# A six-layer decoder on one core: the mixtures split the next expert's weights one step of eight sooner, and the cross attentions copy the transposed sums ahead of the exponential, with what follows it one slot sooner

## The chip, the cores and the metric

The kernel runs as one program on one core of one Trainium2 chip. The metric is the device time of one execution in microseconds (us). The five engines are TensorE (PE; its weight loads are listed as PEld), VectorE (DVE), ScalarE (ACT), GpSimd (POOL) and SyncE (SP, which here only issues transfers).

## What is computed

A decoder block is applied twice to 16 sequences of 128 tokens with 256 features, in float32. Each of the six sublayers is added to the stream after a layer norm:

```
x = x + ssm(norm(x))            # a selective state space layer
x = x + cross_0(norm(x), ctx)   # 16 heads of 16, softmax over 128 keys
x = x + mixture_0(norm(x))      # 2 shared experts + 2 of 4 routed ones, width 1024
x = x + self(norm(x))           # 8 heads of 64
x = x + cross_1(norm(x), ctx)   # as cross_0, with a mask added to the scores
x = x + mixture_1(norm(x))      # 2 of 8 routed experts, then a layer norm
...
scores = jnp.einsum('bhqd,bhkd->bhqk', q, k) * scale      # cross attention
probs = jax.nn.softmax(scores, axis=-1)
out = jnp.einsum('bhqk,bhkd->bhqd', probs, v)
...
rh = jax.nn.relu(jnp.einsum('bsd,edf->bsef', x, rw1) + rb1)   # an expert
eo = jnp.einsum('bsef,efo->bseo', rh, rw2) + rb2
```

## The kernel before

The sublayers run one after another. In each, every engine has its own program written out by hand; the engines meet only in counting semaphores, and each engine executes strictly in its own order. Products of float32 matrices are made from three matmuls: every operand is split into a rounded "high" part (ACT copies it) and a "low" rest (DVE subtracts), and `product` (lines 87 to 89) multiplies low by high, high by low and high by high.

**The mixtures** (`mixture`, whose tiles the profile calls e_..., and `routed_experts`, called e_... too). Tokens are sorted into blocks of 256 rows, one expert to a block: 19 routed blocks in the first mixture, between five and before three blocks of 512 rows for the shared experts, and 23 blocks in the second. A block has 8 steps `f` (FT = 8), and `m = 8n + f` counts steps over all blocks `n`. In step `m`, PE multiplies one 128-wide slice of the first weights with the rows (tile e_u, "up"), and then, LAG = 3 steps late, slice `m - 3` of the hidden layer with the second weights (tile e_a, "down"). Between the two, ACT makes e_hid (relu) and, one step later, its high part e_hid_hi; DVE makes e_hid_lo. In steps 1 and 3 PE also transposes the rows of the next block (e_r), which ACT and DVE split in steps 2 and 4 (e_xnt_hi, e_xnt_lo). In step 3 DVE takes the finished block before (e_block_out, line 2253), and ACT sends it out.

The weights of the next block arrive by SP's transfers in e_raw (two buffers each in the second mixture, one each in the first). They are split in four quarters, two of W1 and two of W2: ACT's `weights_high` makes e_w_hi (lines 1540 and 2082) and DVE's `weights_low` makes e_w_lo (lines 1617 and 2209) and counts up `w_split`. In the program before, this is done in steps 4, 5, 6 and 7. The first up product of a block waits for the second quarter, its first down product for the fourth:

```python
if f == 0:
    pe.wait_ge(s["w_split"], 4 * n + 2)
```

SP waits for the same semaphore before it refills e_raw; in the first mixture it issues the first rows of the first routed block (e_block_in, line 1376) behind the W2 transfer of that block's expert in its queue.

**The cross attentions** (`cross_attention`, tiles x_...; x0 is the unmasked one, x1 the masked one). The work is cut into 64 slots `c`, four for a sequence (ROWS), eight for a unit of two sequences (US); a slot has four heads. In the step of slot `c`, PE makes the scores of `c` (x_s, line 973), transposes the exponentials of slot `c - 2` (x_t, line 983) and multiplies those of slot `c - 3` with the values (x_o, line 997). ACT copies x_t into x_probs_t (line 1089) and makes the exponential of slot `c` (line 1094), for which DVE has taken off the maximum (x0) or DVE has added the mask and found the maximum and POOL has taken it off (x1, line 898). After the four slots of a sequence, ACT copies the sums x_o to x_heads_t (GATHER, line 1082); x_o has one buffer, so PE's next x_o waits for that copy. PE turns them back (BACK, line 1008), DVE divides (SCALE, line 1195), PE transposes (HEADS_TURN, line 1016), ACT and DVE split (x_mixed_hi, line 1100; x_mixed_lo, line 1222), PE multiplies with the output weights (PROJECT, lines 87 to 89 on x_p), and DVE adds (ADD). Each has a lag in slots behind the first slot of its sequence. Work of the next unit lies in fixed places of the eight: transposes in step 3, projections of keys and queries in 5 and of values in 6 on PE, the copies of them in 3, 5, 6 and 7 on ACT and DVE.

Of the kernel before, what the change touches and what calls it, by code (L numbers as in the profile page):

```python
# [759 lines left out]
def cross_attention(core, w, name, masked):  # L760
# [10 lines left out]
    ROWS = SIDES // 2  # L771
# [5 lines left out]

    TURN, USE, GATHER, BACK, SCALE, HEADS_TURN, PROJECT, ADD = 2, 3, 7, 8, 9, 10, 11, 13
    BODY = 2 * US
# [3 lines left out]
    with ExitStack() as ctx:  # L783
# [64 lines left out]
        def at(k, c, lag):  # L848

            c = c - lag  # L850
            return k * BODY + c, k * 2 + c // US, k * 2 * UB + c // ROWS, 0 <= c < SLOTS

        def ends(c, lag):

            return (c - lag) % ROWS == 0 and 0 <= c - lag < SLOTS
# [5 lines left out]
        with nc.Block() as block:  # L861
# [175 lines left out]
            def _(ac):  # L1037
# [39 lines left out]
                def step(k, c):  # L1077
                    if ends(c, GATHER):
                        b = at(k, c, GATHER)[2]
                        ac.wait_ge(s["heads_ready"], 2 + ROWS * b + ROWS)  # L1080
                        ac.wait_ge(s["heads_back"], b + 1)
                        nc.scalar.activation(heads_t[:].rearrange("p r t -> p (r t)"), ps_o[:],
                                             ACT.Copy).then_inc(s["heads_copied"], 1)
                    n, _, _, there = at(k, c, TURN)
                    if there:

                        ac.wait_ge(s["probs_turned"], ROWS + n + 1)
                        ac.wait_ge(s["heads_ready"], n + 1)
                        nc.scalar.activation(probs_t[:, c % 2, :], ps_t[:],
                                             ACT.Copy).then_inc(s["probs_copied"], 1)  # L1090
                    n, t, _, there = at(k, c, 0)
                    if there:
# [151 lines left out]
def mixture(core, w, name, shared, routed):  # L1244
# [39 lines left out]
    with ExitStack() as ctx:  # L1284
# [62 lines left out]
        def changes(n):  # L1347

            return n + 1 < NB and weight_set(n + 1) != weight_set(n)
# [5 lines left out]
        with nc.Block() as block:  # L1355
# [175 lines left out]
            def _(ac):  # L1531
                nc.scalar.preload_act_table(ACT.Exp)

                def weights_high(q, part):

                    ac.wait_ge(s["w1_loaded"] if part < 2 else s["w2_loaded"], 32 * q + 32)
                    hi, whole = (w_1 if part < 2 else w_2)[q % 2][0][:], raw[part // 2][:]
                    a = part % 2
                    cut = slice(a * (hi.shape[1] // 2), (a + 1) * (hi.shape[1] // 2))
                    nc.scalar.activation(hi[:, cut], whole[:, cut], ACT.Copy).then_inc(s["w_high"], 1)  # L1540
# [15 lines left out]
                for m in range(STEPS + STORE_OUT - FT + 1):  # L1556
# [34 lines left out]
                    if m == 8:  # L1591
                        copy_logits(3)
                    if changes(n) and f >= 4:
                        weights_high(weight_set(n + 1), f - 4)
                    n2, late = divmod(m - STORE_OUT, FT)
# [6 lines left out]
            def _(dve):  # L1602
# [134 lines left out]
                for m in range(STEPS + FIRST_OUT - FT + 1):  # L1737
# [18 lines left out]
                    if m < STEPS:  # L1756
# [3 lines left out]
                                                hid_hi[:, m % RING, cols].bitcast(F32), ALU.subtract).then_inc(s["hid_low"], 1)  # L1760
                    if changes(n) and f >= 4:
                        weights_low(weight_set(n + 1), f - 4)
                    if m == SCORES + 1:
# [27 lines left out]
def routed_experts(core, w, name, out):  # L1791
# [15 lines left out]
    with ExitStack() as ctx:  # L1807
# [60 lines left out]
        with nc.Block() as block:  # L1868
# [182 lines left out]
            def _(ac):  # L2051
# [40 lines left out]
                for m in range(STEPS + STORE_OUT - FT + 1):  # L2092
# [9 lines left out]
                    if 0 <= m - 1 < STEPS:  # L2102
                        ac.wait_ge(s["hid_ready"], m)
                        if m - 1 >= RING:
                            ac.wait_ge(s["down_done"], m - RING)
                        nc.scalar.activation(hid_hi[:, (m - 1) % RING, :], hid[:, (m - 1) % HID, :],  # L2106
                                             ACT.Copy).then_inc(s["hid_high"], 1)
                    if f >= 4 and n + 1 < NB:
                        weights_high(n + 1, f - 4)
                    n2, late = divmod(m - STORE_OUT, FT)  # L2110
# [6 lines left out]
            def _(dve):  # L2117
# [120 lines left out]
                for m in range(STEPS + FIRST_OUT - FT + 1):  # L2238
# [3 lines left out]
                    if m < STEPS:  # L2242
                        dve.wait_ge(s["hid_high"], m + 1)
                        nc.vector.tensor_tensor(hid_lo[:, m % RING, :], hid[:, m % HID, :],  # L2244
                                                hid_hi[:, m % RING, :].bitcast(F32), ALU.subtract).then_inc(s["hid_low"], 1)
                    if f >= 4 and n + 1 < NB:
                        weights_low(n + 1, f - 4)
                    n2, late = divmod(m - FIRST_OUT, FT)
# [491 lines left out]
```

## Time and profile before

| | us |
|---|---|
| median of 3 runs | 2202.71 (2199.92 to 2202.73) |
| the profiled execution: its own time | 2201.66 |
| the profiled execution: span from first to last instruction | 2199.8 |
| busy in the span: PE | 1681.7 (76%) |
| busy in the span: DVE | 1566.5 (71%) |
| busy in the span: ACT | 1269.9 (58%) |
| busy in the span: POOL | 808.8 (37%) |
| mean granted TensorE clock | 0.887 |

The busy shares are means over stages with different limits, so they say little about one edit; what a wait costs is read in its own stage. By their instructions, x0 lies at 640 to 840 us of the span, the first mixture at 850 to 1315, x1 at 1540 to 1765 and the second mixture at 1766 to 2200. A timeline row gives start, duration, engine, line, operation and, in brackets, how long the engine had nothing to do before it and what ended that. An engine starts its next instruction a little before the end of the one before, when neither waits.

### The profile page before, as it was taken

The numbers are of one execution on the slowest core, as the hardware profiler recorded it, in microseconds if no ns is written. First come the engines' busy times: TensorE is split into PE (matmuls) and PEld (weight loads), VectorE is DVE, ScalarE is ACT, GpSimd is POOL, SyncE is SP. The second block draws the span as 40 slices with busy tenths as digits, with TensorE's granted clock in tenths as the row PEclk, the third lists the DMA queues.
The fourth block names the chain that finished last, engine by engine and source line by source line (L and its number), as shares of the span: only waits on it lengthen the run. The fifth ranks groups of instructions, "written<-read, shape, count | busy, mean of one in ns | idle before, by whom it ended". The sixth has DMA issues, their size and how long they took to land. (4 is left out here: it accounts for less than half of the span.)

```text
span 2199.8 us, 34289 instructions
## 1 busy us (share of the span) xinstructions
PE 1681.7 (76%) x12397; PEld 1496.6 (68%) x12397; DVE 1566.5 (71%) x2410; ACT 1269.9 (58%) x2420; POOL 808.8 (37%) x427
## 2 busy tenths in 40 slices
PE   5465748655669996989999988996888835999980
PEld 2355546455567775989999976775777725999970
DVE  3998989989957775447767565664877664677656
ACT  4576766856536664447888633332555515888860
POOL 2988887898710000240000153442333343000005
PEclk8786878776789998999999998997999967999995
DMA  5001000000010002035666329001000016666623
GB/s 180 29 30 39 30 29 29 30 29 29 20 39 11 10 6 85 25 103 197 213 223 217 114 87 319 0 0 40 11 11 10 1 60 239 221 211 208 221 92 107
DMA packets 91810, 195.70 MB, mean 89 GB/s; under 512 B 16848, under 2 KB 66640, under 8 KB 80016
## 3 DMA queue, kind: packets, MB, share of 16 engines
q1 hardware_dynamic: 73952, 165.86, 22.7%
q0 software_dynamic: 6144, 16.79, 2.4%
q10 hardware_dynamic: 11568, 11.14, 1.5%
q8 instruction: 87, 1.43, 0.3%
q14 instruction: 59, 0.48, 0.1%
HBM read 150.37 MB, written 43.38 MB: 88 GB/s over the span
## 5 line engine op out<-in xcount | busy, mean ns | idle before, releaser
L87 PE MATMUL e_u<-e_xnt_lo,e_w_hi 128*128 128x256 f32 (+1 forms) x800 | 255.6, 319 | 33.1 <-DVE e_w_lo L2209 14.6
L384 PE MATMUL m_ps_t<-ident,m_h 128*128 128x128 f32 x512 | 102.4, 366 | 214.5 <-DVE m_h L686 184.4
L88 PE MATMUL e_a<-e_w_hi,e_hid_lo 128*128 128x256 f32 x928 | 263.1, 283 | 0.0
L87 PE MATMUL e_a<-e_w_lo,e_hid_hi 128*128 128x256 f32 x928 | 263.0, 283 | 0.0
L89 PE MATMUL e_a<-e_w_hi,e_hid_hi 128*128 128x256 f32 x928 | 262.9, 283 | 0.0
L88 PE MATMUL e_u<-e_xnt_hi,e_w_lo 128*128 128x256 f32 (+1 forms) x800 | 242.6, 303 | 0.0
L89 PE MATMUL e_u<-e_xnt_hi,e_w_hi 128*128 128x256 f32 (+1 forms) x800 | 242.0, 302 | 0.0
L384 PEld LDWEIGHTS m_ps_t<-ident,m_h 128*128 128x128 f32 x512 | 81.7, 189 | 228.3 <-DVE m_h L686 197.1
L1759 DVE TENSOR_TENSOR e_hid_lo<-e_hid,e_hid_hi 128x256 fp32r<-128x256 f32 (+1 forms) x216 | 108.8, 504 | 173.8 <-ACT e_hid_hi L1575 171.6
L671 DVE RECIPROCAL m_quot<-m_quot 128x512 f32<-128x512 f32 x64 | 212.8, 3331 | 27.6 <-POOL m_quot L266 27.3
L1568 ACT ACTIVATE e_hid<-e_u,e_b 128x256 f32<-128x256 f32 (+1 forms) x216 | 116.0, 537 | 139.2 <-PE e_u L89 137.1
L87 PEld LDWEIGHTS e_u<-e_xnt_lo,e_w_hi 128*128 128x128 f32 x800 | 154.5, 193 | 45.5 <-DVE e_w_lo L2209 19.1
L87 PEld LDWEIGHTS e_a<-e_w_lo,e_hid_hi 128*128 128x128 f32 x928 | 178.3, 192 | 3.0 <-DVE e_hid_lo L1759 0.2
L88 PEld LDWEIGHTS e_a<-e_w_hi,e_hid_lo 128*128 128x128 f32 x928 | 178.4, 192 | 2.5
L89 PEld LDWEIGHTS e_a<-e_w_hi,e_hid_hi 128*128 128x128 f32 x928 | 178.4, 192 | 0.0
L560 ACT ACTIVATE m_ps_e<-m_delta,m_half_rate 128x512 f32<-128x512 f32 x128 | 83.3, 683 | 150.8 <-DVE m_h L686 150.7
L395 PEld LDWEIGHTS m_ps_y<-ident,m_ht 128*128 128x128 f32 x1024 | 161.8, 246 | 8.6 <-issue 8.5
L395 PE MATMUL m_ps_y<-ident,m_ht 128*128 128x128 f32 x1024 | 164.2, 329 | 0.0
L89 PEld LDWEIGHTS e_u<-e_xnt_hi,e_w_hi 128*128 128x128 f32 x800 | 154.2, 193 | 5.9
L88 PEld LDWEIGHTS e_u<-e_xnt_hi,e_w_lo 128*128 128x128 f32 x800 | 155.1, 194 | 2.9
L686 DVE TENSOR_TENSOR_SCAN m_h<-m_decay,m_ps_e 128x1024 f32<-128x1024 f32 x64 | 146.3, 2287 | 2.2
L295 POOL TENSOR_TENSOR m_wb<-m_den,m_quot 128x2048 f32<-128x2048 f32 x32 | 145.0, 4531 | 2.5
(391 smaller groups left out, 4755.8 us busy)
## 6 DMA issues: line engine op xcount, KB each, us to landing
e_raw<-in_e_W SPq DMA_DIRECT2D x90, 1024.0 KB, 4.8
m_b_all<-m_rows SPq DMA_DIRECT2D x32, 512.0 KB, 3.7
regions<-zeros SPq DMA_DIRECT2D x1, 16384.0 KB, 53.4
sorted_out<-e_block_out ACTq DMA_DIRECT2D x42, 256.0 KB, 2.2
e_block_in<-regions SPq DMA_DIRECT2D x23, 256.0 KB, 3.2
e_b<-in_e_b SPq DMA_DIRECT2D x45, 128.0 KB, 5.0
sorted_in<-zeros SPq DMA_DIRECT2D x1, 4864.0 KB, 18.3
e_block_in<-sorted_in SPq DMA_DIRECT2D x19, 256.0 KB, 5.4
```

Source lines behind the costliest of these rows:

```text
L87: nc.tensor.matmul(out, lh, rl, start=first, stop=False, skip_group_check=skip)
L88: nc.tensor.matmul(out, ll, rh, start=False, stop=False, skip_group_check=skip)
L89: return nc.tensor.matmul(out, lh, rh, start=False, stop=last, skip_group_check=skip)
L295: nc.gpsimd.tensor_tensor(wb[:, at].rearrange("p k c t -> p k (c t)"), den[:, at].rearrange("p k c t -> p k (c t)"), quot[:, at].rearrange ...
L384: last = nc.tensor.transpose(ps_t[:, b // 2, left:left + P], h[:, at, k, c, b * P:(b + 1) * P], ident[:])
L395: last = nc.tensor.matmul(ps_y[:, c, b * P:(b + 1) * P], ht[:, j % 2, b, c * P:(c + 1) * P], ident[:], start=(n == 0 and b == 0), stop=(n ...
L560: last = nc.scalar.activation(ps_e[:, c, :], delta[:, g % 2, c, :], ACT.Tanh, scale=half_rate[:, c, n:n + 1])
L671: nc.vector.reciprocal(quot[:, at, c, :], quot[:, at, c, :]).then_inc(s["half_inverted"], 1)
L686: nc.vector.tensor_tensor_scan(h[:, at, k].rearrange("p c t -> p (c t)"), a, e, 0.0, ALU.mult, ALU.add).then_inc(s["state_ready"], 1)
L1568: nc.scalar.activation(hid[:, m % HID, cols], ps_u[m % UP][:, cols], ACT.Relu, bias=b_1[:, weight_set(n) % 4, f:f + 1]).then_inc(s["hid_re ...
L1759: nc.vector.tensor_tensor(hid_lo[:, m % RING, cols], hid[:, m % HID, cols], hid_hi[:, m % RING, cols].bitcast(F32), ALU.subtract).then_inc ...
```

## The change

In both mixtures the four quarters of the next expert's weights are split in steps 3 to 6 in place of 4 to 7, on ACT and on DVE. In both cross attentions ACT, in its step, copies x_t first, then the sums x_o, then makes the exponential; and GATHER, BACK, SCALE, HEADS_TURN, PROJECT and ADD each come one slot sooner. The copy of the sums so stands in the same step as the last x_o product of the sequence.

```diff
-    TURN, USE, GATHER, BACK, SCALE, HEADS_TURN, PROJECT, ADD = 2, 3, 7, 8, 9, 10, 11, 13
+    TURN, USE, GATHER, BACK, SCALE, HEADS_TURN, PROJECT, ADD = 2, 3, 6, 7, 8, 9, 10, 12
...
                 def step(k, c):
+                    n, _, _, there = at(k, c, TURN)
+                    if there:
+
+                        ac.wait_ge(s["probs_turned"], ROWS + n + 1)
+                        ac.wait_ge(s["heads_ready"], n + 1)
+                        nc.scalar.activation(probs_t[:, c % 2, :], ps_t[:],
+                                             ACT.Copy).then_inc(s["probs_copied"], 1)
                     if ends(c, GATHER):
                         b = at(k, c, GATHER)[2]
                         ac.wait_ge(s["heads_ready"], 2 + ROWS * b + ROWS)
                         ac.wait_ge(s["heads_back"], b + 1)
                         nc.scalar.activation(heads_t[:].rearrange("p r t -> p (r t)"), ps_o[:],
                                              ACT.Copy).then_inc(s["heads_copied"], 1)
-                    n, _, _, there = at(k, c, TURN)
-                    if there:
-
-                        ac.wait_ge(s["probs_turned"], ROWS + n + 1)
-                        ac.wait_ge(s["heads_ready"], n + 1)
-                        nc.scalar.activation(probs_t[:, c % 2, :], ps_t[:],
-                                             ACT.Copy).then_inc(s["probs_copied"], 1)
...
-                    if changes(n) and f >= 4:
-                        weights_high(weight_set(n + 1), f - 4)
+                    if changes(n) and 3 <= f < 7:
+                        weights_high(weight_set(n + 1), f - 3)
...
-                    if changes(n) and f >= 4:
-                        weights_low(weight_set(n + 1), f - 4)
+                    if changes(n) and 3 <= f < 7:
+                        weights_low(weight_set(n + 1), f - 3)
...
-                    if f >= 4 and n + 1 < NB:
-                        weights_high(n + 1, f - 4)
+                    if 3 <= f < 7 and n + 1 < NB:
+                        weights_high(n + 1, f - 3)
...
-                    if f >= 4 and n + 1 < NB:
-                        weights_low(n + 1, f - 4)
+                    if 3 <= f < 7 and n + 1 < NB:
+                        weights_low(n + 1, f - 3)
```

On DVE in the second mixture, steps 2 to 5 of a block stood like this before (e1_ is the second mixture's prefix; the first row takes steps 1 and 2):

```order
L2244 TENSOR_TENSOR e1_hid_lo<-e1_hid,e1_hid_hi 128x256 x2
L2253 TENSOR_TENSOR e1_block_out<-e1_a3,e1_b_2 128x512
L2214 TENSOR_TENSOR e1_xnt_lo1<-e1_r,e1_xnt_hi1 128x256
L2244 TENSOR_TENSOR e1_hid_lo<-e1_hid,e1_hid_hi 128x256
L2209 TENSOR_TENSOR e1_w1_lo1<-e1_raw_11,e1_w1_hi1 128x1024
L2244 TENSOR_TENSOR e1_hid_lo<-e1_hid,e1_hid_hi 128x256
L2209 TENSOR_TENSOR e1_w1_lo1<-e1_raw_11,e1_w1_hi1 128x1024
```

and stand so now:

```order
L2244 TENSOR_TENSOR e1_hid_lo<-e1_hid,e1_hid_hi 128x256 x2
L2209 TENSOR_TENSOR e1_w1_lo1<-e1_raw_11,e1_w1_hi1 128x1024
L2253 TENSOR_TENSOR e1_block_out<-e1_a3,e1_b_2 128x512
L2214 TENSOR_TENSOR e1_xnt_lo1<-e1_r,e1_xnt_hi1 128x256
L2244 TENSOR_TENSOR e1_hid_lo<-e1_hid,e1_hid_hi 128x256
L2209 TENSOR_TENSOR e1_w1_lo1<-e1_raw_11,e1_w1_hi1 128x1024
```

The first quarter has moved ahead of the block's output, which now lies between the two W1 quarters together with the split of the rows; the second quarter comes one e_hid_lo sooner.

On ACT in x1, steps 6 and 7 of a unit stood like this before (x1_q1_... are the even heads' queries of the next unit):

```order
L1089 ACTIVATE x1_probs_t<-x1_t 128x512
L1094 ACTIVATE x1_shifted<-x1_shifted 128x512
L1098 REGISTER_ALU
L1100 ACTIVATE x1_mixed_hi<-x1_p 128x256
L1069 ACTIVATE x1_q1_0<-x1_q_all,x1_side 128x512
L1069 ACTIVATE x1_q1_2<-x1_q_all,x1_side 128x512
L1080 ISA
L1082 ACTIVATE x1_heads_t<-x1_o 128x512
L1087 REGISTER_ALU
L1089 ACTIVATE x1_probs_t<-x1_t 128x512
L1094 ACTIVATE x1_shifted<-x1_shifted 128x512
```

and stand so now (the copy of x_t is line 1083 here and the copy of the sums line 1089):

```order
L1083 ACTIVATE x1_probs_t<-x1_t 128x512
L1087 ISA
L1089 ACTIVATE x1_heads_t<-x1_o 128x512
L1094 ACTIVATE x1_shifted<-x1_shifted 128x512
L1069 ACTIVATE x1_q1_0<-x1_q_all,x1_side 128x512
L1069 ACTIVATE x1_q1_2<-x1_q_all,x1_side 128x512
L1081 REGISTER_ALU
L1083 ACTIVATE x1_probs_t<-x1_t 128x512
L1094 ACTIVATE x1_shifted<-x1_shifted 128x512
```

The copy of the sums has moved from behind the exponential, x_mixed_hi and two query copies to ahead of all of them; x_mixed_hi has left this step for the one before.

## Rows read from the trace of the kernel before

**Rows 1.** Busy time by engine in a stretch; the last three: granted clock, DMA share, GB/s.
```profile
1850.40:2120.80 270.40, 256.44 (x2104) 252.18 (x2103) 191.76 (x317) 220.04 (x464) 0.00 (x0) 1.00 0.61 205
1570.00:1745.00 175.00, 153.04 (x1460) 132.73 (x1460) 133.64 (x253) 96.84 (x180) 63.12 (x58) 0.96 0.03 8
```

**Rows 2.** Who waited for line 2209, second mixture: us, times.
```profile
  PE e_u L87: 14.6, 22
```

**Rows 3.** Who waited for line 1617, first mixture: us, times.
```profile
  PE e_u L87: 12.9, 19
```

**Rows 4.** Timeline at a block's end, second mixture: ACT, DVE, then PE.
```profile
1922.40 0.41 ACT L2106 ACTIVATE e_hid_hi<-e_hid 128x256 fp32r<-128x256 f32 x1
1922.97 0.39 ACT L2086 ACTIVATE e_xnt_hi<-e_r 128x256 fp32r<-128x256 f32 x1 [0.15 <-PE e_r L2016]
...
1924.06 0.41 ACT L2106 ACTIVATE e_hid_hi<-e_hid 128x256 fp32r<-128x256 f32 x1
1924.37 1.05 ACT L2082 ACTIVATE e_w_hi<-e_raw 128x1024 fp32r<-128x1024 f32 x1
...
1924.84 0.68 DVE L2253 TENSOR_TENSOR e_block_out<-e_a,e_b 128x512 f32<-128x512 f32 x1
1925.44 0.41 DVE L2214 TENSOR_TENSOR e_xnt_lo<-e_r,e_xnt_hi 128x256 fp32r<-128x256 f32 x1
1926.11 0.43 DVE L2244 TENSOR_TENSOR e_hid_lo<-e_hid,e_hid_hi 128x256 fp32r<-128x256 f32 x1 [0.26 <-ACT e_hid_hi L2106]
...
1928.08 1.22 DVE L2209 TENSOR_TENSOR e_w_lo<-e_raw,e_w_hi 128x1024 fp32r<-128x1024 f32 x1
...
1928.28 0.28 PE L88 MATMUL e_a<-e_w_hi,e_hid_lo 128*128 128x256 f32 x1
1928.40 0.28 PE L89 MATMUL e_a<-e_w_hi,e_hid_hi 128*128 128x256 f32 x1
1929.35 0.39 PE L87 MATMUL e_u<-e_xnt_lo,e_w_hi 128*128 128x256 f32 x1 [0.67 <-DVE e_w_lo L2209]
```

**Rows 5.** Timeline at the first routed block, first mixture: SP's issues, then PE.
```profile
964.48 0.33 SPq L1362 DMA_DIRECT2D e_raw<-in_e_W  x1
...
965.95 0.90 SPq L1376 DMA_DIRECT2D e_block_in<-sorted_in  x2
...
971.15 0.69 PE L1447 MATMUL e_r<-ident,e_block_in 128*128 128x128 f32 x2 [5.56 <-DMA e_block_in<-sorted_in]
```

**Rows 6.** The page's DMA issues, second mixture's rows: KB each, us to landing.
```profile
e_block_in<-regions SPq DMA_DIRECT2D x23, 256.0 KB, 3.2
```

**Rows 7.** PE's waits in x0, 660 to 830 us: total us, times, longest.
```profile
PE x_p L87 <- DVE x_mixed_lo L1222: 7.1, 13, 0.7
PE x_o L997 <- ACT x_heads_t L1082: 7.0, 14, 0.8
```

**Rows 8.** The same in x1, 1570 to 1745 us.
```profile
PE x_o L997 <- ACT x_heads_t L1082: 22.0, 13, 1.9
```

**Rows 9.** Timeline of step 7 of a unit in x1: PE, ACT, DVE, POOL.
```profile
1646.50 1.05 PE L973 MATMUL x_s<-x_k,x_q 128*128 128x128 f32 x8
1647.39 0.60 PE L983 MATMUL x_t<-ident,x_shifted 128*128 128x128 f32 x4
1649.51 0.43 PE L997 MATMUL x_o<-x_probs_t,x_v 128*32 128x128 f32 x8 [1.52 <-ACT x_heads_t L1082]
...
1647.65 1.32 ACT L1069 ACTIVATE x_q<-x_q_all,x_side 128x512 f32<-128x512 f32 x2
1648.88 0.58 ACT L1082 ACTIVATE x_heads_t<-x_o 128x512 f32<-128x512 f32 x1
...
1649.00 0.41 DVE L1222 TENSOR_TENSOR x_mixed_lo<-x_p,x_mixed_hi 128x256 fp32r<-128x256 f32 x1
...
1649.16 1.04 POOL L898 TENSOR_TENSOR x_shifted<-x_masked_s,x_top 128x512 f32<-128x512 f32 x1 [2.34 <-DVE x_top L1212]
```

**Rows 10.** Timeline, x1, step 3 of a unit: PE's first instruction after a wait.
```profile
1632.41 0.51 PE L997 MATMUL x_o<-x_probs_t,x_v 128*32 128x128 f32 x8 [1.86 <-ACT x_heads_t L1082]
```

## The prediction, as put on record before the changed kernel ran

> **What bounds the kernel now.** I read the page first, then busy time and clock by stage, then PE's waits in each stage that the change touches, then the timeline around the longest of these waits. By stage the picture is plain [rows 1]: in 270.4 us of the second mixture PE is busy for 256.4, ACT for 220.0 and DVE for 191.8, at full clock, with a DMA share of 0.61. PE bounds it, and what can be won is PE's waiting. Nearly all of that is one wait: the first up product of a block waits for the second quarter of its weights, 22 times and 14.6 us in the second mixture [rows 2], 19 times and 12.9 us in the first [rows 3]. That makes 41 block changes.
>
> In the cross attentions PE leads too. It waits for two things there: the copy of the sums on ACT, because x_o has one buffer, and x_mixed_lo on DVE, ahead of the output projection. In x0 the two take 7.0 and 7.1 us in 170 [rows 7]; in x1 the first takes 22.0 us in 175, up to 1.9 at a time [rows 8]. x1 also loses clock: its mean grant is 0.96 [rows 1], where 1.00 is the level of 2.4 GHz and 0.50 that of 1.2 GHz. So 0.04 x 175 x 2 = 14 us passed at 1.2 GHz, and half of that, 7 us, is lost. PE's first instruction behind a wait of 1.86 us [rows 10] lasts 0.51 us, against 0.43 for the same behind a wait of 1.52 [rows 9].
>
> **The mixtures, part by part.** No work is added or taken away. The cost of a block change today [rows 4]: PE's last matmul of a block starts at 1928.40, matmuls follow each other at 0.12 (1928.28, 1928.40), so it could go on at 1928.52; it goes on at 1929.35, 0.05 after the second quarter ends (1928.08 + 1.22 = 1929.30), and its first matmul takes 0.39 for 0.28. That is 0.83 + 0.11 = 0.94 us.
>
> Now the second quarter's new time, walked through on the same rows. An ACT instruction starts 0.10 before the end of the one ahead (1924.06 + 0.41 to 1924.37), a DVE one 0.08 (1924.84 + 0.68 to 1925.44). On ACT, e_w_hi follows the e_hid_hi of 1922.40, at 1922.71. It takes 1.05, e_xnt_hi 0.39 and e_hid about 0.47, each less 0.10, so the next e_hid_hi starts at 1924.32, 0.26 later than before (1924.06). DVE's e_hid_lo moves with it, and the first e_w_lo can start where e_block_out did, at 1924.84 + 0.26 = 1925.10. Behind it: e_block_out at 1926.24 (+ 1.14), e_xnt_lo at 1926.84 (+ 0.60), e_hid_lo at 1927.18 (+ 0.34), second e_w_lo at 1927.53 (+ 0.35), which ends at 1928.75. Before, it was 1929.30. **A full step (12 matmuls, 1.4 us) earlier in the program buys only 0.55 us**, since e_block_out and e_xnt_lo now lie between the two quarters, where they lay ahead of both. PE goes on at about 1928.80 in place of 1929.35, and a wait of about 0.28 stays. I take 41 x 0.55 = 22.6 us.
>
> The bounds: if nothing lay between, the whole 0.94 would go, 38.5 us. If ACT overlapped nothing, the e_hid_hi would start at 1924.72, 0.66 later than before, and only 0.15 would be left: 6 us. The two overlaps are read on these very instructions, so I stay near the middle.
>
> What covers the moved work: e_hid_lo of step 4 must be there when PE starts its down product. It ends at 1927.18 + 0.43 = 1927.61; that product has six matmuls, the last at 1928.40, so it starts at 1927.80. The margin is 0.19 us. The refills of e_raw are released by the same quarters, so they move with them; from refill to use stays a block less 5 steps as before.
>
> One transfer order changes in the first mixture [rows 5]. SP issues the W2 refill at 964.48, when the last quarter is split, and the first routed rows at 965.95, behind it in one queue. They arrive at 971.15, after 5.2 us, and PE stands for 5.56 us. In the second mixture the same 256 KB take 3.2 us [rows 6]. The refill now goes out a step of a 512-row block sooner, 2 x 12 x 0.12 = 2.9 us, and is mostly through when the rows are issued. I take 5.2 - 3.2 = 2.0 us; the bounds are 0 and 2.9. The Trainium skill (Trainium Kernel Development and Optimization, Key Constraints) speaks against it: transfers from SP, ACT and POOL all run on the same 16 DMA engines and interleave. By that the refill would now share them with POOL's last scattered rows, whose landing lets SP issue, and the sum would be 2.0 us smaller.
>
> **The cross attentions, part by part.** The copy of the sums stood behind the exponential, and in x1 behind POOL. [Rows 9] show it: even queries at 1647.65 for 1.32, the sums' copy at 1648.88, PE at 1649.51. Now it follows the copy of x_t, whose input PE finishes just before the sums, so PE's next x_o finds it done. These waits go: 16 sequences x 0.5 (7.0 / 14) = 8 us in x0 and 16 x 1.7 (22.0 / 13) = 27 us in x1.
>
> But the wait for x_mixed_lo stood in the same PE step behind them and was partly covered. DVE does x_mixed_lo only after the maximum of its step, so it ends 2.91 us after the scores started (1649.00 + 0.41 - 1646.50) [rows 9]. PE has scores (0.89), transposes (0.53) and x_o (0.36) until it asks for it, 1.8 us. So about 1.1 us stay, 16 times, in each attention. In x0 that is 17.6 against 16 x 1.05 = 16.8 now (7.0 / 14 + 7.1 / 13): plus 1 us.
>
> In x1 a second wait opens, once a unit. Slot 7's exponential cannot start before 1649.16 + 1.04 + 0.05 = 1650.25; then come that (0.55), two query copies (1.25) and the copy of x_t (0.60), until 1652.65. PE, without the old stop, needs that buffer after 3 score products (2.67), 2 transposes (1.06), 2 x_o (0.72) and the turning back (0.49), at 1646.50 + 4.94 = 1651.44. So it waits 1.2 us, 8 times, 9.6 us. x_mixed_hi of that sequence stands behind the next late exponential, which adds 0 to 0.5 to the projection's wait, 8 times, 4 us at most. Together x1 has 17.6 + 9.6 + 4 = 31 us of waits for 27: plus 4 to 5 us, I take 5. The bounds are minus 9 (no second wait) and plus 8.
>
> The clock: no single wait is then as long as 1.86. I take half of the 7 us back, 3.5, between 0 and 7. The Trainium skill (TensorE: Matmul & The Clock Gate, Part 1) has the gate follow how busy the array was lately, not one wait. By that nothing would come back here, since PE's waits in x1 sum to more than before, and the sum would be 3.5 us higher.
>
> **The sum**, against the profiled execution's own 2201.66 us (span 2199.8, 1.9 around it): - 22.6 - 2.0 + 1 + 5 - 3.5 = - 22.1, so 2179.6. The median of the runs stands 1.05 above that execution: 2180.6, rounded 2181.
>
> **The rivals.**
> 1. The block change goes entirely (0.12). It needs DVE to fit e_block_out and e_xnt_lo elsewhere, or quicker than the rows say. Then 38.5 for 22.6: 2165 us. Against it: e_block_out is in program order between the quarters.
> 2. The cross attentions gain what they were relieved of (0.05): minus 35 of waits, minus 7 of clock, and the mixtures' 24.6: about 2136. It needs x_mixed_lo to be early, which the DVE row denies.
> 3. The clock in x1 falls in every unit (0.13), since two waits of over 1 us now lie within 6 us. Eight falls, one a unit, at twice today's loss (my estimate) cost 14 us for 7: plus 7 for minus 3.5, and with the upper bound of the waits 2181 + 10 + 3 = 2194.
> 4. The mixtures' wait only changes its name (0.05): the quarter is there, but e_hid_lo behind it comes late and PE's down product stands. Then about 2202.
> 5. Slower (0.05), one mechanism: DVE falls behind in steps 3 and 4, and e_hid_lo misses its margin of 0.19. It decides once e_hid_lo is 0.19 + 0.55 = 0.74 late; 1.0 us late would cost 41 x (0.81 - 0.55) = 11 us over before: 2214. For it speaks that DVE gets 1.14 more in step 3; against it that step 7 becomes empty and DVE is idle for 29% of the stage.
>
> **How the numbers follow.** The forecast as summed has 0.60, with its own range of 2172 to 2190. The range 2168 to 2194 takes in rival 3 and part of 1. A measurement of this kernel tells 0.2%, 4.4 us, from no change. Faster: 0.60 + 0.12 + 0.05 + 0.13 = 0.90; same, rival 4: 0.05; slower, rival 5: 0.05.
>
> **What would show it.** In the second mixture block changes come every 12.3 us for 12.9 (the 270.4 us are 21 blocks), PE still waits for e_w_lo 22 times, about 0.1 to 0.3 us, and e_block_out stands between the quarters. In the first mixture the wait for the first rows is about 3.6 us. In both attentions x_o waits for x_heads_t nowhere, x_p waits for x_mixed_lo 16 times at 1.1 or more, and in x1 x_t waits for x_probs_t. I am wrong if the block period is above 12.6 or below 12.1, or if the attentions together move by more than 10 us.

## The result, and the profile after

The changed kernel takes 2174.89 us (median of 4 runs, 2171.91 to 2175.8) beside 2201.32 us for the kernel before (4 runs, 2198.39 to 2202.73): a ratio of 0.9876, with a 95% interval of 0.9862 to 0.9889; the medians are 26.4 us apart. The profiled execution took 2175.8 us, its span is 2174.0, and the mean granted clock is 0.887 as before. The forecast was 2181, the range 2168 to 2194.

First, where the 25.8 us between the two spans lie. I took the first and the last start of one instruction of each stage (e_hid in the mixtures, ACT's relu; x_masked_s in x1), for which the view of one tile gives a row. These are the rows of the changed kernel, with shortest, median and longest duration in ns and first and last start in us:

```profile
L1568 ACT ACTIVATE e_hid<-e_u,e_b x216: 457/476/714, 860.6 to 1294.9; 128x256 f32<-128x256 f32 x76, 128x512 f32<-128x512 f32 x32
L1209 DVE TENSOR_TENSOR x_masked_s<-x_s,x_mask x64: 673/691/693, 1537.7 to 1739.5; 128x512 f32<-128x512 f32 x64
L2100 ACT ACTIVATE e_hid<-e_u,e_b x184: 458/475/480, 1828.2 to 2107.3; 128x256 f32<-128x256 f32 x184
```

and these are the same of the kernel before:

```profile
L1568 ACT ACTIVATE e_hid<-e_u,e_b x216: 462/475/714, 861.1 to 1304.8; 128x256 f32<-128x256 f32 x76, 128x512 f32<-128x512 f32 x32
L1209 DVE TENSOR_TENSOR x_masked_s<-x_s,x_mask x64: 672/691/693, 1547.8 to 1751.3; 128x512 f32<-128x512 f32 x64
L2100 ACT ACTIVATE e_hid<-e_u,e_b x184: 462/475/476, 1840.7 to 2133.4; 128x256 f32<-128x256 f32 x184
```

| stretch | before | after | difference |
|---|---|---|---|
| start to the first mixture's first e_hid (x0 lies in it) | 861.1 | 860.6 | -0.5 |
| first mixture, first to last e_hid | 443.7 | 434.3 | -9.4 |
| to x1's first x_masked_s (self attention) | 243.0 | 242.8 | -0.2 |
| x1, to the second mixture's first e_hid | 292.9 | 290.5 | -2.4 |
| second mixture, first to last e_hid | 292.7 | 279.1 | -13.6 |
| to the end of the span | 66.4 | 66.7 | +0.3 |

So 23 of the 25.8 us are the mixtures' and 3 at most the attentions'. The attentions' share is smaller still. x0 takes 197.6 us from its first exponential to its last x_stream (846.24) in both kernels, so the 0.5 lies outside it. x1 takes 1.4 us less from its first x_masked_s to its last x_stream (1764.2 before, 1752.7 after). The other 1.0 of its row lies between there and the second mixture's first e_hid, where nothing was changed; over the kernels of this document that stretch takes 75.1 to 77.3 us.

**The block change.** Busy time and clock over 21 blocks of the second mixture, the same columns as in [rows 1]. The stretch is 257.6 us where it was 270.4, for the same work; PE is now busy for all but 1.3 of it:

```profile
1838.10:2095.70 257.60, 256.29 (x2105) 252.24 (x2104) 185.45 (x315) 216.72 (x463) 0.00 (x0) 1.00 0.63 215
```

Who waited for the second mixture's e_w_lo, to be read beside [rows 2]. The 14.6 us of PE are gone from the list; what is left is put down to the weight load, 21 times 0.27 (before, the weight load had a row of its own beside PE's: 19.1 us, 22 times):

```profile
  PEld e_u L87: 5.6, 21
```

The timeline at a block's end, ACT, DVE, then PE, as in [rows 4]:

```profile
1918.41 1.05 ACT L2082 ACTIVATE e_w_hi<-e_raw 128x1024 fp32r<-128x1024 f32 x1
...
1919.98 0.42 ACT L2106 ACTIVATE e_hid_hi<-e_hid 128x256 fp32r<-128x256 f32 x1
...
1920.78 1.22 DVE L2209 TENSOR_TENSOR e_w_lo<-e_raw,e_w_hi 128x1024 fp32r<-128x1024 f32 x1
1921.91 0.69 DVE L2253 TENSOR_TENSOR e_block_out<-e_a,e_b 128x512 f32<-128x512 f32 x1
1922.51 0.42 DVE L2214 TENSOR_TENSOR e_xnt_lo<-e_r,e_xnt_hi 128x256 fp32r<-128x256 f32 x1
1922.84 0.42 DVE L2244 TENSOR_TENSOR e_hid_lo<-e_hid,e_hid_hi 128x256 fp32r<-128x256 f32 x1
1923.18 1.22 DVE L2209 TENSOR_TENSOR e_w_lo<-e_raw,e_w_hi 128x1024 fp32r<-128x1024 f32 x1
...
1923.51 0.28 PE L87 MATMUL e_a<-e_w_lo,e_hid_hi 128*128 128x256 f32 x1
...
1924.11 0.28 PE L89 MATMUL e_a<-e_w_hi,e_hid_hi 128*128 128x256 f32 x1
1924.45 0.39 PE L87 MATMUL e_u<-e_xnt_lo,e_w_hi 128*128 128x256 f32 x1
```

e_block_out and e_xnt_lo stand between the two quarters. The second quarter ends at 1924.40 and PE goes on at 1924.45, as before 0.05 behind it. PE's pause is 0.34 from start to start, 0.22 over the 0.12 at which matmuls follow each other, and no bracket stands behind the row: each matmul is listed as 0.28 long, so a pause of this size is hidden under the modelled end of the one before. A short pause of PE has to be read from the starts. By them it is 0.34 or 0.35 at 21 block changes, where it was 0.94 or 0.95 at 22.

**The first routed rows** of the first mixture, beside [rows 5], SP's issues, then PE:

```profile
961.47 0.33 SPq L1362 DMA_DIRECT2D e_raw<-in_e_W  x1
...
969.98 0.90 SPq L1376 DMA_DIRECT2D e_block_in<-sorted_in  x2
...
972.76 0.69 PE L1447 MATMUL e_r<-ident,e_block_in 128*128 128x128 f32 x2 [7.36 <-DMA e_block_in<-sorted_in]
```

The W2 refill goes out 3.0 us sooner, as the change says. The rows go out 4.0 us later and land 2.8 us behind their issue; PE waits 7.36 us for 5.56.

**The attentions.** PE's waits in x0 (660 to 830 us) and, in the last two rows, in x1 (1560 to 1735 us), beside [rows 7, 8]; total us, times, longest:

```profile
PE x_p L87 <- DVE x_mixed_lo L1222: 14.1, 13, 1.2
...
PE x_p L87 <- DVE x_mixed_lo L1222: 15.2, 13, 1.4
PE x_t L983 <- ACT x_probs_t L1083: 8.0, 7, 1.4
```

The wait for the copied sums is gone from both. x_mixed_lo took its place. In x0, 14.1 us stand against 7.1 + 7.0 before, and in x1, 23.2 against 22.0. The clock is whole in this stretch now:

```profile
1560.00:1735.00 175.00, 151.57 (x1482) 128.26 (x1482) 136.31 (x259) 96.07 (x183) 63.58 (x59) 1.00 0.03 8
```

### The profile page after: what moved, and what is told of

Same layout as the page of the kernel before. It is cut to its first block and busy times, and to the rows that moved or that the text cites. A ratio compares the mean times of both kernels' runs of the same rounds, so it can differ in the third digit from the quotient of the medians.

```text
span 2174.0 us, 34289 instructions
## 1 busy us (share of the span) xinstructions
PE 1678.0 (77%) x12397; PEld 1489.4 (69%) x12397; DVE 1553.7 (71%) x2410; ACT 1258.1 (58%) x2420; POOL 808.1 (37%) x427
## 5 line engine op out<-in xcount | busy, mean ns | idle before, releaser
L88 PE MATMUL e_u<-e_xnt_hi,e_w_lo 128*128 128x256 f32 (+1 forms) x800 | 242.8, 303 | 0.0
L671 DVE RECIPROCAL m_quot<-m_quot 128x512 f32<-128x512 f32 x64 | 212.8, 3332 | 27.5 <-POOL m_quot L266 27.3
```

The costliest lines, as they stand in the source:

```text
L88: nc.tensor.matmul(out, ll, rh, start=False, stop=False, skip_group_check=skip)
L671: nc.vector.reciprocal(quot[:, at, c, :], quot[:, at, c, :]).then_inc(s["half_inverted"], 1)
```

## The experiments

All are compared with the kernel before, which ran on the same chip beside them (medians of 2199.4 to 2201.6 us; 2201.32 for the changed kernel's own group). A difference of 2 us between runs of different groups can lie in the groups.

| run | median us | ratio to before, 95% interval |
|---|---|---|
| mixtures only | 2177.42 | 0.9901 (0.9886 to 0.9915) |
| attentions only | 2200.11 | 0.9998 (0.9989 to 1.0006) |
| ACT's order and sums' copy only, old lags behind | 2173.80 | 0.9879 (0.9864 to 0.9893) |
| a slot between x_mixed_lo and projection | 2141.06 | 0.9728 (0.9716 to 0.9741) |
| e_block_out two steps later, second mixture | 2171.20 | 0.9862 (0.9844 to 0.9880) |
| quarters in steps 2 to 5 | 2165.92 | 0.9836 (0.9822 to 0.9849) |
| first rows ahead of the W2 refill | 2169.54 | 0.9861 (0.9846 to 0.9876) |
| slot, quarters 2 to 5, rows first | 2129.95 | 0.9679 (0.9666 to 0.9692) |
| slot, outputs later in both, rows first | 2130.95 | 0.9675 (0.9662 to 0.9688) |
| the same, with ACT's query copies spread | 2133.68 | 0.9689 (0.9676 to 0.9702) |
| best setting of each stage | 2125.04 | 0.9649 (0.9635 to 0.9663) |

### 1. The mixtures alone

The attentions as before, the four pieces of the diff in the mixtures kept.

> Only the mixtures' quarters move to steps 3 to 6; the cross attentions are those of before. Theory (nearly the whole gain is the second quarter coming earlier, 0.6 us for each of 41 block changes, and the first routed rows come later by 1.6 us): 24.6 - 1.6 = 23 us less than before, block changes of the second mixture every 12.27 us. Rival (the cross attentions carry a part of the 26 us, through their clock): 20 us less or under. Rival on the first routed rows: if their late landing is chance and no effect of the W2 refill, e_block_in is issued near 965.95 (or the same distance behind the last scatter) here, and PE waits about 5.5 us or less; if it is an effect, the wait is again above 7 us.

Measured: 0.9901, 22 us less. Blocks of the second mixture come every 12.27 us (e_block_out at 1909.02, 1921.29, 1933.55), and from the first e_hid to the last the stages are shorter by 12.2 us (first mixture, 861.1 to 1292.6) and 13.4 (second, 1827.4 to 2106.7): 25.6. PE's wait for the first rows is 5.21 us here, though e_block_in is issued at 968.11. By the wait alone that would be chance; but the rows' issue stands 5.07 us behind the last scatter's, where it was 3.05, and run 7 settles it. That is more than the 22 between the medians, since the profiled execution is the quickest of its four (2175.33). The interval takes in the theory's 23 us and the rival's 20.

### 2. The attentions alone

The diff's first two pieces kept, the mixtures' quarters in steps 4 to 7.

> Only the cross attentions are changed; the mixtures' quarters stay in steps 4 to 7. Theory (x0 and x1 end one slot sooner and x1 keeps full clock, but the wait for x_mixed_lo takes the place of the one for the copied sums): 2 to 4 us less than before, x1's granted clock 1.00 where it was 0.96. Rival (the recorded prediction's sum for this part, +1 +5 -3.5): 2 us more than before. Rival (the two parts are not independent and this one alone is worth over 8 us): ratio under 0.997. First routed rows as in the kernel before, since SP issues the refill when it did: wait near 5.6 us; 7 us or more would say that their landing has nothing to do with the mixtures' change.

Measured: no difference that can be told. That is less than the theory gave: of its 2 to 4 us the interval leaves 2.4 at most. The recorded sum for this part, 1 + 5 - 3.5 = 2.5 us more, lies above the interval's upper end of 1.3. The trace has the same waits as in the changed kernel (x_mixed_lo 16.7 us in x0 and 18.0 in x1, 16 times each, x_probs_t 10.2), x1 from its first to its last x_masked_s in 201.9 us for 203.5, and full clock from 1560 to 1735. SP issues the refill at 964.67 and the first rows at 966.05, as in the kernel before.

The units of x1 show how the change nets out. This is the time from the first x_masked_s of a unit to that of the next, for units 1 to 7:

| | 1 | 2 | 3 | 4 | 5 | 6 | 7 |
|---|---|---|---|---|---|---|---|
| before | 21.86 | 26.29 | 28.03 | 27.94 | 26.42 | 27.97 | 26.47 |
| changed | 22.23 | 26.60 | 27.05 | 27.08 | 27.06 | 26.82 | 26.74 |
| run 2, attentions only | 22.22 | 26.59 | 27.07 | 27.09 | 27.06 | 26.86 | 26.74 |
| run 3, order and copy only | 21.56 | 26.09 | 27.66 | 27.66 | 27.63 | 27.49 | 25.91 |
| run 4, a slot ahead of the projection | 22.23 | 24.28 | 24.87 | 24.87 | 24.87 | 24.65 | 24.55 |

Before, units 2 to 7 were either 26.3 to 26.5 or 28.0 long, and the three long ones hold a drop of the clock: 1.5 to 1.6 us each over unit 5, 4.7 in all. The seven units together are 1.4 us shorter in the changed kernel, so its new waits cost 3.3.

### 3. ACT's order and the sums' copy alone

```diff
-    ... GATHER, BACK, SCALE, HEADS_TURN, PROJECT, ADD = 2, 3, 6, 7, 8, 9, 10, 12
+    ... GATHER, BACK, SCALE, HEADS_TURN, PROJECT, ADD = 2, 3, 6, 8, 9, 10, 11, 13
```

> The changed kernel with one part of the cross attentions undone: ACT's order and the sums' copy stay one slot sooner, but what follows (turning back, scaling, transposing, projecting, adding) has its old lags 8, 9, 10, 11 and 13. Theory (the wait for x_mixed_lo of 1.1 to 1.4 us is a matter of the distance in work between DVE's maximum and PE's projection in one step, which the lag doesn't change, while the second wait, x_t for x_probs_t in x1, comes from HEADS_TURN's copy falling in the slot of the query copies): x_p still waits for x_mixed_lo 14 to 16 times in both, but x_t's wait for x_probs_t goes in x1 for the most part: 5 to 9 us less than the changed kernel in x1, 1 us less in x0, so 2166 to 2169 for 2175. Rival (both waits belong to the order alone): the same time as the changed kernel within 2 us. Rival (the sooner lags carry the gain): 4 us or more longer than the changed kernel.

Measured: 2173.80, the changed kernel's time within 2 us. The expected gain of 5 to 9 us did not come, and by the time alone the rival would hold. The trace says something else. PE's waits in x1:

```profile
PE x_p L87 <- DVE x_mixed_lo L1222: 22.3, 16, 1.9
...
PE x_t L983 <- ACT x_probs_t L1083: 1.7, 3, 1.1
```

The second wait did go, from 10.2 us to 1.7. But the projection then falls in a slot where x_mixed_lo is 1.88 late, and behind four of these waits (1.88 to 1.90) the clock drops. PE's row, then two stretches of 2 us with their granted clock, third from the end:

```profile
1621.83 0.39 PE L87 MATMUL x_p<-x_lo,x_mixed_hi 128*128 128x256 f32 x1 [1.88 <-DVE x_mixed_lo L1222]
...
1622.00:1624.00 2.00, 2.00 (x12) 2.00 (x13) 0.00 (x0) 0.80 (x2) 1.80 (x2) 0.63 0.00 0
1624.00:1626.00 2.00, 2.00 (x12) 2.00 (x11) 0.00 (x0) 1.03 (x2) 0.00 (x0) 0.52 0.28 102
```

Units 2 and 7 have no drop and take 26.09 and 25.91 here, 0.5 and 0.8 less than in the changed kernel; those with one take 27.5 to 27.7.

### 4. A slot between x_mixed_lo and the projection

```diff
-    TURN, USE, GATHER, BACK, SCALE, HEADS_TURN, PROJECT, ADD = 2, 3, 6, 7, 8, 9, 10, 12
+    TURN, USE, GATHER, BACK, SCALE, HEADS_TURN, MIXED_LOW, PROJECT, ADD = 2, 3, 6, 7, 8, 9, 10, 11, 12
...
-                    if ends(c, PROJECT):
-                        dve.wait_ge(s["mixed_high"], at(k, c, PROJECT)[2] + 1)
+                    if ends(c, MIXED_LOW):
+                        dve.wait_ge(s["mixed_high"], at(k, c, MIXED_LOW)[2] + 1)
```

> The changed kernel with a slot between x_mixed_lo (DVE, still 10 slots behind) and the projection on PE (11 in place of 10). Theory (PE's 14 to 16 waits of 1.1 to 1.4 us ahead of x_p in each attention are for x_mixed_lo of the same step, and they took the place of the wait for the copied sums): x_p waits for x_mixed_lo nowhere, x0 and x1 lose 15 and 18 us of waits, 25 to 33 us in all where nothing else steps in: about 2145. In x1 the masked chain over DVE, POOL and ACT may step in: then x0 gains 15 and x1 under 8, about 2155. Rival (PE isn't what sets the attentions' time, and the wait only changes its name): within 4 us of the changed kernel.

Measured: 2141.06, which is 34 us less than the changed kernel and just over the top of the forecast of 25 to 33. PE set the attentions' time, and x_mixed_lo was what it waited for. Of PE's waits in x1, 1530 to 1705 us, only one kind is left in the view:

```profile
PE x_t L983 <- ACT x_probs_t L1083: 9.0, 14, 1.4
```

and a stretch of x1 is now this full, at full clock:

```profile
1605.00:1630.00 25.00, 23.65 (x232) 20.06 (x231) 20.82 (x41) 14.51 (x28) 9.83 (x10) 1.00 0.04 10
```

x1 takes 2.2 us less a unit than in the changed kernel, x0 2.4 (22.96 for 25.33). That is two projections a unit at 1.1 to 1.2 us each.

### 5. The block's output two steps later

```diff
-    FIRST_OUT = FT - 1 + LAG + 1
+    FIRST_OUT = FT - 1 + LAG + 1 + 2
```

in the second mixture alone.

> The changed kernel with one constant of the second mixture raised by 2: e_block_out (and its store) two steps later, in step 5 of a block, so that it lies behind both W1 quarters in place of between them. Theory (the second quarter comes only 0.55 sooner than before since e_block_out, 1.14 on DVE with what it waits for, lies between the quarters): the second quarter ends over 0.5 us earlier still, PE's wait for e_w_lo goes, block changes of the second mixture come every 12.0 to 12.1 us for 12.27, 22 x 0.2 = 4 to 5 us less than the changed kernel, about 2170. Rival (DVE's or ACT's order upstream, the e_hid_hi behind the first e_w_hi, sets the second quarter): 12.27 as before, the same time within 1 us.

Measured: 2171.20. The view of who waited for e_w_lo lists nobody, and blocks come every 11.95 us:

```profile
1925.24 0.68 DVE L2253 TENSOR_TENSOR e_block_out<-e_a,e_b 128x512 f32<-128x512 f32 x1
1937.19 0.68 DVE L2253 TENSOR_TENSOR e_block_out<-e_a,e_b 128x512 f32<-128x512 f32 x1
```

0.32 less than 12.27 is the 0.22 of pause and 0.10 for the first matmul behind it. So what stood between the quarters held the second one back. The stage is 6.6 us shorter (272.5 for 279.1); 1.8 us of it were lost ahead of the stage's first block. They are not this edit's, since they are lost while the experts are chosen. PE goes on from its last wait for e_chosen 42.5 to 42.7 us after x1's last x_stream in this run and in runs 2, 6 and 11, but after 40.8 to 40.9 in the changed kernel and in runs 7 and 8. What makes the difference is not shown.

### 6. The quarters in steps 2 to 5

```diff
-                    if 3 <= f < 7 and n + 1 < NB:
-                        weights_low(n + 1, f - 3)
+                    if 2 <= f < 6 and n + 1 < NB:
+                        weights_low(n + 1, f - 2)
```

and the same for `weights_high`, in both mixtures.

> The changed kernel with the quarters of both mixtures in steps 2 to 5 in place of 3 to 6. Theory (the rest of the wait, 0.2 to 0.3 us a block change, goes too, once the second quarter stands ahead of e_block_out): block changes every 12.0 to 12.1 us for 12.27, 41 x 0.2 = 8 us less, about 2166. Rival 1 (the raw weights of the next expert are not there that early: the refill of W1 lands less than 2 steps ahead): ACT's first e_w_hi waits for the DMA, and the gain is smaller or gone. Rival 2 (e_hid_lo, with a quarter and the rows' split ahead of it, comes late for the down product): the wait changes its name, same time within 2 us.

Measured: 2165.92, on the theory's figure, but by two causes. Blocks come every 12.09 us, not 11.95. PE no longer waits for e_w_lo, but e_hid_lo stands behind the rows' split now, and a down product loses some hundredths: e_hid_lo ends at 1928.56, the first matmul starts at 1928.62 and takes 0.38, and the next follows at 1928.83, 0.21 behind it for 0.12. 2.8 and 3.7 us come from the blocks of the two mixtures. The rest is mainly the first routed rows, for which PE waits 3.1 us here in place of 7.4.

### 7. The first rows ahead of the W2 refill

```diff
-                    load_set(i + 2, bass.ds(e + shared, 1))
+                    load_half(i + 2, bass.ds(e + shared, 1), 0)
                     if i == 0:
                         sp.wait_ge(s["sorted_ready"], 16 * TOP * TILES)
                         load_rows(0)
+                    load_half(i + 2, bass.ds(e + shared, 1), 1)
```

> The changed kernel with SP's order at the first routed block of the first mixture changed: W1's refill, then the wait for POOL's scattered rows, then the first rows, and only then W2's refill. Theory A (the refill shares the DMA engines with the last scattered rows and makes their landing late, from 965.95 to 970 us): e_block_in is issued within 4 us of POOL's last scatter (962.7), at 965.5 to 966.5, it lands in 2.8 to 3.2 us, and PE waits about 3.5 us for 7.4: 3 to 4 us less. Theory B (the landing of the last scattered row varies by itself, whatever the refill): e_block_in is issued at 968 or later again, and PE waits over 5 us. W2's late refill may give a new wait at the down product, 12 matmul groups later; 0 to 2 us.

Measured: 2169.54, 5 us less than the changed kernel. SP's issues, then PE:

```profile
965.30 0.39 SPq L1376 DMA_DIRECT2D e_block_in<-sorted_in  x1
965.79 0.41 SPq L1362 DMA_DIRECT2D e_raw<-in_e_W  x1
...
967.88 0.44 PE L1448 MATMUL e_r<-ident,e_block_in 128*128 128x128 f32 x2 [2.59 <-DMA e_block_in<-sorted_in]
```

SP waits only for the landing of POOL's scattered rows now, and that comes 2.70 us behind the issue of the last one. Over the runs that distance follows where the W2 refill stands:

| run | W2 refill, relative to the last scatter's issue | first rows' issue, relative to it | PE's wait |
|---|---|---|---|
| before | +1.58 | 3.05 | 5.6 |
| 2 | +1.57 | 2.95 | 6.1 |
| changed | -1.23 | 7.28 | 7.4 |
| 1 | -1.23 | 5.07 | 5.2 |
| 3 | -1.25 | 7.22 | 7.2 |
| 4 | -1.24 | 6.85 | 6.9 |
| 5 | -1.24 | 6.97 | 7.2 |
| 6 | -4.05 | 3.07 | 3.1 |
| 7 | behind the rows | 2.70 | 2.6 |

A refill issued 1.2 us ahead of the last scatter delays its landing by 2 to 4.5 us; one that is 4 us ahead of it, or behind, does not. The DMA share shows the two together (second column from the end; the changed kernel, then run 7 without the refill):

```profile
964.00:966.00 2.00, 1.40 (x12) 1.20 (x10) 0.75 (x2) 1.21 (x2) 0.00 (x0) 1.00 0.93 322
968.00:970.00 2.00, 0.00 (x0) 0.00 (x0) 0.00 (x0) 0.00 (x0) 0.00 (x0) 1.00 0.11 45
```
```profile
964.00:966.00 2.00, 1.29 (x11) 1.09 (x10) 0.86 (x2) 1.11 (x2) 0.00 (x0) 1.00 0.19 66
```

Theory A holds. At 968 to 970 the share is 0.11 while SP still waits, though the refill has landed by 966.83. From 966.9 to 970, 50 packets of POOL's queue and 35 of SP's still move; in run 7 the same 0.26 MB of POOL's queue are through within the 2.7 us. So it is the scattered rows that come late; why their tail outlasts the refill isn't shown.

### 8. Three edits together

Runs 4, 6 and 7 in one kernel.

> Three edits of these runs together on the changed kernel: a slot between x_mixed_lo and the projection (minus 34 us by its own run), quarters in steps 2 to 5 (minus 8 by theory), first routed rows ahead of the W2 refill (minus 3.5 by theory). If the parts are independent, as the two halves of the change were (mixtures alone 0.9901, attentions alone 0.9998, together 0.9876): 2175 - 34 - 8 - 3.5 = 2129 us. Rival (the parts cost each other something at the borders of the stages): 2133 or more.

Measured: 2129.95, against 2129 by the sum. The sum took the blocks' part of run 6 alone. The three runs' measured gains over the changed kernel (33.8, 9.0 and 5.4) would give 2126.7, but runs 6 and 7 both hold the same gain on the first routed rows, over 4 us, and it can be had once. With that the parts add up within the spread of the runs (2126.35 to 2132.88).

### 9. Outputs later in both mixtures

Runs 4 and 7, the quarters in steps 3 to 6, and `+ 2` on FIRST_OUT in both mixtures.

> As the run with three edits together, but with the quarters back in steps 3 to 6 and the blocks' outputs two steps later in both mixtures in place of quarters in steps 2 to 5: a slot between x_mixed_lo and the projection, first routed rows ahead of the W2 refill, e_block_out in step 5. Theory (block changes every 11.95 us as in the second mixture's own run, where quarters in steps 2 to 5 gave 12.09, since e_hid_lo then slips behind quarter and rows): 41 x 0.14 = 6 us less than the run with quarters in steps 2 to 5, 2124 for 2130. Rival (in the first mixture the output's step doesn't matter, since PE's rest there is another): 2127 to 2130. Rival (the two steps at the end of each mixture, where the last output and the sum over experts come later, cost what is won): 2130 or more.

Measured: 2130.95; the last rival holds. Blocks do come every 11.95 us in the second mixture (272.5 over the stage for 275.4 in run 8). But from the first mixture's last e_hid to the first query product of self attention it is 20.7 us (1273.2 to 1293.9) for 16.3 in run 8 (1271.4 to 1287.7), since `MIX` is counted from FIRST_OUT there. The first mixture's blocks didn't gain in the sum (427.8 for 427.3): PE waits for e_hid_lo 6 times, 2.5 us.

### 10. ACT's query copies spread

```diff
-                    for half in range(2):
-                        if ahead(c, 6 + half):
-                            even_heads(t + 1, (c // US + 1) % 2, (2 * half, 2 * half + 1))
+                    if ahead(c, 6):
+                        even_heads(t + 1, (c // US + 1) % 2, (0, 1))
+                    if ahead(c, 7):
+                        even_heads(t + 1, (c // US + 1) % 2, (2,))
+                    if there and c % US == 0 and c >= US:
+                        even_heads(t, c // US % 2, (3,))
```

on run 9's kernel.

> The run before this one, with the last of ACT's even query copies of a unit moved from slot 7 to slot 0 of the next unit. Theory (in x1, x_t waits for x_probs_t once or twice a unit, 9.0 us in 175 with the projection's slot in place, because two query copies of 0.62 each stand behind a late exponential in slot 7): half of this wait goes, 4 to 5 us less than the run before it, x0 unchanged. Rival (the exponential itself, behind POOL, is what is late, and the copy's place is of no account): the same within 1 us. Rival (slot 0, with a copy more, is late for the transpose of its own): the wait moves to slot 0 or 1, same or up to 3 us more.

Measured: 2133.68. Nothing is won: x_t waits for x_probs_t for 10.2 us in place of 8.8, 14 times, and a unit still takes 24.88. The wait is only spread otherwise (1.2 us at most for 1.4), so the place of this one copy doesn't make it. Whether the late exponential behind POOL does, as the rival says, isn't shown.

### 11. The best setting of each stage

Run 8's kernel, with the second mixture as in run 5 (quarters in steps 3 to 6, output in step 5).

> The best setting seen for each stage: the projection's slot in both attentions, rows first and quarters in steps 2 to 5 in the first mixture (its block output stays in step 3), quarters in steps 3 to 6 with the output in step 5 in the second mixture. Theory (later outputs cost 4.7 us behind the first mixture's last block, as the run with both showed, and nothing behind the second's, while its blocks gain 0.14 each, 275.4 to 272.5 over the stage): 3 us less than the run with quarters in steps 2 to 5 in both, 2127 for 2130. Rival (the stage's start in front of the first block takes it back, as 1.8 us were lost there in the second mixture's own run): 2129 to 2131.

Measured: 2125.04, 0.9649 of the kernel before and the fastest here. The span is 2124.2. The second mixture takes 272.6 us from its first e_hid to its last for 275.4 in run 8, as the theory had it. The rival's loss ahead of the first block is there too, 1.8 us, but the first mixture takes 425.6 for 427.3.

## Why the prediction was right, and where it was not

**What bounds it, and the block change: right, by the mechanism named.** The period was forecast at 12.3 and is 12.27, e_block_out stands between the quarters, and run 5 shows that it is what held the second quarter. The chain in the rows after reads 1.13, 0.60, 0.33 and 0.34 where the walk had 1.14, 0.60, 0.34 and 0.35. The term was 0.55 and measured 0.60 (12.87 to 12.27). 0.04 of that is that e_hid_hi follows e_w_hi by 1.57, where I had 1.61. Over 41 changes that is 24.6 for 22.6. The 22 waits are listed 21 times, with the weight loads; I had said under PE.

**e_hid_lo's margin: right.** It ends at 1923.26, ahead of the product that starts at 1923.51. Run 6 is where it gives way.

**The first routed rows: wrong, in sign and size.** The step was that the refill, being out sooner, would be mostly through when the rows are issued: minus 2.0. Their landing did shorten, from 5.2 to 2.8 us. But their issue waits for POOL's scattered rows, and these the refill delayed by 4.0 us, so that PE went on 1.6 us later. I took the time of that issue as fixed. The Trainium skill (Trainium Kernel Development and Optimization, Key Constraints) lets transfers of all queues interleave on the same engines; the trace agrees, 2.70 us from the last scatter to the rows' issue without the refill in between and up to 7.28 with it. By it I had priced the term at no gain; it was a loss of 1.6.

**x0: wrong by a term left out.** I had plus 1, and x0 itself came out even. The waits for x_mixed_lo came out as 1.1 us each, as forecast, and a unit takes 25.33 for 25.23. The last exponential starts 2.0 us later (836.95 for 834.91), but one slot fewer stands behind it, and the stage ends at the same 846.24. The sum had no term for the shorter tail.

**x1's waits: right in kind and nearly in size.** The wait for x_probs_t opened, 10 times and 10.2 us (8 and 9.6 forecast), and x_mixed_lo made 18.0. Over seven units the cost is 3.3 us by the table in run 2; I had 5 over eight.

**The clock in x1: more came back than I took.** Before, it dropped four times from 1570 to 1745 us, behind waits of 1.87, 1.86, 1.86 and 1.75. None of these drops is left. Three of them cost 4.7 us by the table in run 2; with about 1.5 for the fourth, an estimate from those three, 6 us came back for the 3.5 taken. In the changed kernel the grant falls only at the stage's end: it is 0.67 from 1744 to 1748, behind a wait of 1.67. In the kernel before it was whole in that part, from 1755 to 1764. x1 also got no shorter tail, where x0 did: from the last x_masked_s to the last x_stream it takes 13.2 us for 12.9. The Trainium skill (TensorE: Matmul & The Clock Gate, Part 1) has the gate follow how busy the array was lately. From it I had worked out that nothing would come back, as the waits sum to more. That reading doesn't hold: PE's waits for x_heads_t, x_mixed_lo and x_probs_t in x1 sum to 28.2 us in the changed kernel, with no drop up to 1744, to 27.1 before, with four, and to 24.0 in run 3, with four. So the sum of the waits did not decide. The drops stand behind the longest single waits, though not behind each of them.

**The sum.** -24.6 for -22.6 in the block changes, +1.6 for -2.0, -0.5 for +1, and for x1 -2.4 for +1.5 make -25.9, against -25.8 between the spans. Of these, 0.5 at x0 and 1.0 at x1 passed in stretches that no edit touches, so x0 itself gave 0 and x1 -1.4. The misses of +3.6 and of -7.4 partly cancelled, and that the forecast came within 6 us is in part luck. The step to the median is in it too: I put it 1.05 us above the profiled execution, and it lies 0.9 below. Rival 3, the clock falling in every unit, did not happen. Rival 2's price was real, since run 4 took 34 us out of the attentions, but it takes an edit that this change didn't have. Runs 2 and 4 together show what I had passed over: moving a consumer and its producer sooner together leaves the wait between them, and a slot between the two takes it away.

## What to carry to other kernels

When two pieces of work are moved sooner, look at what now lies between them, and read from the rows when the later one ends. A wait for a value made in the same step by a busy engine needs a step between maker and user, not an earlier step for both. A refill that is free to go sooner can delay the transfer that another queue's semaphore is waiting for; issue what PE waits for first.

## What the runs showed of the hardware

Pauses of PE shorter than the modelled end of a matmul (0.22 us here, 21 times) carry no wait of PE's own in the profile; the starts show them. And the granted clock dropped to 0.50 behind single waits within otherwise busy work: behind four of the six waits of 1.75 to 1.87 us from 1570 to 1745 before, and behind the four of 1.88 to 1.90 in run 3. It did not behind any of up to 1.62 (before) or 1.38 (changed) from 1570 to 1735. Waits of 1.86 and 1.84, one of 1.75 at 1753.57, and one of 1.77 in run 3 also passed without a drop, so their length alone doesn't settle it, and what does is open. A drop cost 1.5 to 1.6 us of a 26 us unit. The kernel before, in its first unit with such a drop:

```profile
1604.00:1606.00 2.00, 1.61 (x16) 1.39 (x17) 0.71 (x2) 1.29 (x3) 1.54 (x2) 0.83 0.00 0
1606.00:1608.00 2.00, 2.00 (x11) 2.00 (x11) 0.00 (x0) 1.03 (x3) 0.73 (x1) 0.50 0.03 8
1608.00:1610.00 2.00, 2.00 (x20) 1.63 (x20) 0.69 (x1) 0.71 (x2) 0.00 (x0) 0.82 0.39 131
```
